# Causal attention: even and odd heads on two row halves of TensorE, score and turned tiles issued in pairs

### Which function is being tuned?

```python
Q1, Q2 = Q[..., :8], Q[..., 8:]            # per head; K likewise
A1 = einsum('bhqd,bhkd->bhqk', Q1, K1) / sqrt(8)
A2 = einsum('bhqd,bhkd->bhqk', Q2, K2) / sqrt(8)
A1, A2 = where(causal, A1, -inf), where(causal, A2, -inf)
attn = softmax(A1) - lam * softmax(A2)
O = einsum('bhqk,bhkd->bhqd', attn, V)     # then RMS norm per head, and O @ Wo
```

### What does the change do?

Even heads now lie on rows 0 to 50 and odd heads on rows 64 to 114 of the query and key tiles, and a matmul reads only its own half, so the zeros in the query tile are gone. Turned tiles and score tiles are cut into 12 jobs a group each. Job n of the turned kind is issued with job n of the score kind of the group two ahead; the two have equal widths and lie on opposite halves. The mask on the diagonal block is added by two matmuls of 64 rows and 64 columns instead of one of 128 rows and 128 columns. Each kind has three PSUM banks (before: two for scores, four for turned tiles), and a job waits until the job three before it has been read out. Blocks of 256 and 128 keys share a bank by two heads, which are read by one exponential. The maxima go back by four DMAs of three rows instead of three DMAs.

```diff
-    units = []
-    for qt in range(J):
-        per = {1: 4, 2: 2}.get(qt + 1, 1)
-        units += [(qt, list(range(i, i + per)), T // per) for i in range(0, 4, per)]
+    T_JOBS = [(0, [0]), (0, [1]), (0, [2]), (0, [3]), (1, [0]), (1, [1]), (1, [2]), (1, [3]),
+              (2, [0, 2]), (2, [1, 3]), (3, [0, 2]), (3, [1, 3])]
+    S_JOBS = [(3, [1]), (3, [0]), (3, [3]), (3, [2]), (2, [1]), (2, [0]), (2, [3]), (2, [2]),
+              (1, [1, 3]), (1, [0, 2]), (0, [1, 3]), (0, [0, 2])]
+    NJ = len(T_JOBS)
+    IN_SLOT = [range(0, 4), range(4, 8), range(8, 10), range(10, 12)]
+    BANKS = 3
+    AHEAD = 2
+    ROW = 64
...
-        qs = sb("qs", [P, 2, maps, H // 2, 2, T], BF16)
+        qs = sb("qs", [P, 2, maps, H // 2, T], BF16)
...
-        s_psum = ps("s_psum", [P, 2, T], F32)
-        sT_psum = ps("sT_psum", [P, 4, T], F32)
+        s_psum = ps("s_psum", [P, BANKS, T], F32)
+        sT_psum = ps("sT_psum", [P, BANKS, T], F32)
...
-                    for s in range(3):
-                        to = qs[ROWS + s:ROWS + s + 1, par, c, pair:pair + 2, :, :].rearrange("o a b n -> o (a b) n")
-                        sp.dma_start(to, maxT[4 * s:4 * s + 4, g % 2, :]).then_inc(max_stored[g % 2], 16)
+                    for hp in range(2):
+                        r = ROW * hp + HALF
+                        for l in range(2):
+                            own = 6 * hp + 3 * l
+                            sp.dma_start(qs[r:r + 3, par, c, pair + l, :], maxT[own:own + 3, g % 2, :])\
+                                .then_inc(max_stored[g % 2], 16)
...
+                def scores(g, n, k, par):
+                    qt, heads = S_JOBS[n]
+                    c, pair, hp = head_of(g, heads[k])
+                    r = ROW * hp
+                    mm(s_tile(n, k), qs[r:r + HALF, par, c, pair, qt * P:(qt + 1) * P], ks[r:r + HALF, par, c, pair, 0:width(qt)],
+                       start=True, stop=True, skip_group_check=True)
+                def scores_later(n, k, half):
+                    qt, heads = S_JOBS[n]
+                    r, at = ROW * (heads[k] % 2), width(qt) - P + half * ROW
+                    return mm(s_tile(n, k)[:, at:at + ROW], later_w[r:r + ROW, half, :], later_m[r:r + ROW, 0, :],
+                              start=False, stop=True, skip_group_check=True)
+                def turned(g, n, k, par):
+                    kt, heads = T_JOBS[n]
+                    c, pair, hp = head_of(g, heads[k])
+                    r = ROW * hp
+                    mm(t_tile(n, k), ks[r:r + HALF + 3, par, c, pair, kt * P:(kt + 1) * P],
+                       qs[r:r + HALF + 3, par, c, pair, start_q(kt):T], start=True, stop=True, skip_group_check=True)
...
+                def job_pair(b, n, tg, t_par, sg, s_par, first=False):
+                    if not (first and n < BANKS):
+                        pe.wait_ge(prob_ready, NJ * (G * b + tg) + n - BANKS + 1)
+                        pe.sem_inc(st.tick, 1)
+                    pe.wait_ge(s_free, NJ * (G * b + sg) + n - BANKS + 1)
                     pe.sem_inc(st.tick, 1)
+                    for k in range(len(T_JOBS[n][1])):
+                        turned(tg % G, n, k, t_par)
+                        scores(sg % G, n, k, s_par)
+                        for half in range(2):
+                            t_last = turned_later(n, k, half)
+                            s_last = scores_later(n, k, half)
+                    t_last.then_inc(sT_in_psum, 1)
+                    s_last.then_inc(s_in_psum, 1)
...
-                    for i in range(4):
-                        score(n + i, own, gm, kt, i, first=first and kt == 0)
-                        if i in UNIT_AFTER:
-                            some_units(b, par, todo[UNIT_AFTER.index(i):][:1])
+                    for n in IN_SLOT[kt]:
+                        job_pair(b, n, g, par if g < G else 1 - par, g + AHEAD, par if g + AHEAD < G else 1 - par, first)
...
+                        nc.scalar.activation(prob[:, at:at + 2 * len(heads) - 1:2, start_q(kt):T],
+                                             sT_psum[:, n % BANKS, 0:len(heads) * W].rearrange("p (h w) -> p h w", w=W),
+                                             ACT.Exp, scale=SCALE).then_inc(prob_ready, 1)
...
-                        for u in range(quota(s - 1), quota(s)):
-                            unit(NU * G * b + u, u)
+                        for n in IN_SLOT[kt]:
+                            maxima(b, g + AHEAD, n)
```

More of the change, by code:

```diff
@@ L1053, in attention_stage @@
     lead_order = [(x, 0) for x in prepare] + [second.pop(0) for _ in range(3)]
[L1054 to L1057, removed]
+    for u in range(AHEAD * NJ):
+        lead_order.append(("S", u))
+        if u == NJ + 1:
+            lead_order.append(("maxima", 0))
         elif u % 2 == 1 and second:
@@ L1060, in attention_stage @@
     lead_order += second
-    lead_in = [x for x in lead_order if x[0] != "unit"]
+    lead_in = [x for x in lead_order if x[0] != "S"] + [("maxima", 1)]
     NT = len(tensors)
@@ L1090, in attention_stage @@
         va = sb("va", [P, 2, J, H, VP], F32)
-        row_max = sb("row_max", [P, 2, J * 4], F32)
-        max_rest = sb("max_rest", [P, 2, J * 4], F32)
-        max_parts = sb("max_parts", [P, 2, J, 3, 4], BF16)
+        row_max = sb("row_max", [P, 2, J, 2, 2], F32)
+        max_rest = sb("max_rest", [P, 2, J, 2, 2], F32)
+        max_parts = sb("max_parts", [P, 2, J, 2, 2, 3], BF16)
         maxT = sb("maxT", [12, 2, T], BF16)
@@ L1100, in attention_stage @@
         o_allT = sb("o_allT", [P, CW, T], F32)
-        zeros = sb("zeros", [P, J * 4], F32)
-        s_psum = ps("s_psum", [P, 2, T], F32)
-        sT_psum = ps("sT_psum", [P, 4, T], F32)
+        zeros = sb("zeros", [P, J, 2, 2], F32)
+        s_psum = ps("s_psum", [P, BANKS, T], F32)
+        sT_psum = ps("sT_psum", [P, BANKS, T], F32)
         pv_psum = ps("pv_psum", [P, T], F32)
-        ident, ident16, causal_q, causal_k = (consts[k] for k in ("ident", "ident16", "causal_q", "causal_k"))
+        ident, ident16, later_w, later_m = (consts[k] for k in ("ident", "ident16", "later_w", "later_m"))
         scratch = nc.dram_tensor(f"{name}_stack", [2, maps, 2, 2, TERMS, DH, H // 2 * T], BF16, kind="Internal").ap()
@@ L1163, in load_stack @@
                         for g in range(2):
-                            rows = slice(g * HALF, (g + 1) * HALF)
-                            sp.dma_start(qs[rows, par, c, :, g, :],
+                            rows = slice(g * ROW, g * ROW + HALF)
+                            sp.dma_start(qs[rows, par, c, :, :],
                                          scratch[par, c, 0, g].rearrange("t d (i n) -> (t d) i n", n=T))\
@@ L1221, in _ @@
                 for par in range(2):
-                    for c in range(maps):
-                        sp.dma_start(ks[ROWS:ROWS + 3, par, c], w["minus_ones"]).then_inc(fixed_rows, 16)
+                    for hp in range(2):
+                        r = ROW * hp + HALF
+                        sp.dma_start(ks[r:r + 3, par].rearrange("p c h t -> p (c h) t"), w["minus_ones"]).then_inc(fixed_rows, 16)
                 for x, n in lead_order:
@@ L1227, in _ @@
                         store_max(None, 0, n)
+                    elif x == "S":
+                        pass
                     elif x[0] == "project":
@@ L1329, in _ @@
                 mm = nc.tensor.matmul
[L1331 to L1338, removed]
-                    pe.sem_inc(st.tick, 1)
[L1340 to L1346, removed]
-                    last.then_inc(s_in_psum, 1)
@@ L1349, in score, with s_tile @@
[L1349 to L1361, removed]
+                def s_tile(n, k):
+                    qt, heads = S_JOBS[n]
+                    return s_psum[:, n % BANKS, k * width(qt):(k + 1) * width(qt)]
@@ new lines, in turned_later @@
+                def turned_later(n, k, half):
+                    kt, heads = T_JOBS[n]
+                    r, at = ROW * (heads[k] % 2), half * ROW
+                    return mm(t_tile(n, k)[:, at:at + ROW], later_w[r:r + ROW, 2 + half, :], later_m[r:r + ROW, 1, :],
+                              start=False, stop=True, skip_group_check=True)
+                def job_pair(b, n, tg, t_par, sg, s_par, first=False):
[3 more added lines that the diff above has]
+                    pe.wait_ge(s_free, NJ * (G * b + sg) + n - BANKS + 1)
+                    pe.sem_inc(st.tick, 1)
+                    for k in range(len(T_JOBS[n][1])):
[6 more added lines that the diff above has]
+                    s_last.then_inc(s_in_psum, 1)
@@ L1363, in pv, with job_alone @@
+                def job_alone(g, n):
+                    if g > 0 or n >= BANKS:
+                        pe.wait_ge(s_free, NJ * g + n - BANKS + 1)
+                    for k in range(len(S_JOBS[n][1])):
+                        scores(g, n, k, 0)
+                        for half in range(2):
+                            last = scores_later(n, k, half)
```

(90 more changed lines are left out.)

46 lines of the change are left out of this document (21 added, 25 removed).

### What did one profiled run look like?

How to read it: one execution, slowest core, us unless ns; L and a number is a source line. 1 busy time by engine, 2 the same in 40 slices (tenths; PEclk the granted TensorE clock), 3 DMA queues, 4 the chain that set the end, 5 groups by cost and what they waited for, 6 DMA issues and landing times. The chain is left out here.

```text
span 2336.3 us, 39585 instructions
## 1 busy us (share of the span) xinstructions
PE 1729.0 (74%) x10236; PEld 976.5 (42%) x10236; DVE 1337.2 (57%) x2831; ACT 962.3 (41%) x2166; POOL 728.7 (31%) x790
## 2 busy tenths in 40 slices
PE   3293359997999899799951944999955555479998
PEld 3282125554555455455541832444423333234443
DVE  4021236665666566566641213666669999856666
ACT  1151116664665566566610522444421111134444
POOL 1504503342333323233225032101136667511110
PEclk9997569999999999999965976999965555589999
DMA  6122572423243342424261222000000000010000
GB/s 171 50 69 78 113 151 48 84 57 71 57 92 67 65 83 63 79 57 74 53 168 45 67 73 69 19 9 18 18 26 14 27 13 27 19 43 13 18 18 13
DMA packets 169188, 134.26 MB, mean 57 GB/s; under 512 B 15265, under 2 KB 162140, under 8 KB 167100
## 3 DMA queue, kind: packets, MB, share of 16 engines
q1 hardware_dynamic: 164936, 123.88, 23.3%
q0 software_dynamic: 4096, 8.40, 1.2%
HBM read 74.00 MB, written 57.41 MB: 56 GB/s over the span
## 5 line engine op out<-in xcount | busy, mean ns | idle before, releaser
L1540 DVE TENSOR_REDUCE s_row_max<-s_s_psum 128x1 f32<-128x384 f32 (+3 forms) x735 | 452.8, 638 | 229.8 <-PE s_s_psum L1345 219.6
L1469 ACT ACTIVATE s_prob<-s_sT_psum 128x512 f32<-128x512 f32 (+3 forms) x1040 | 398.3, 445 | 235.5 <-PE s_sT_psum L1359 227.6
L1357 PE MATMUL s_sT_psum<-s_qs,s_ks 99*128 99x512 bf16 (+3 forms) x1040 | 293.2, 305 | 37.4 <-issue 24.4
L1343 PE MATMUL s_s_psum<-s_ks,s_qs 96*128 96x128 bf16 (+3 forms) x1070 | 292.7, 306 | 34.3 <-DMA s_ks<-s_stack 15.6
L1359 PE MATMUL s_sT_psum<-causal_k,ident 128*128 128x128 bf16 x1040 | 221.4, 222 | 0.0
L1345 PE MATMUL s_s_psum<-causal_q,ident 128*128 128x128 bf16 x1070 | 212.1, 223 | 0.0
L1730 POOL TENSOR_TENSOR s_weighted<-s_prob,s_kv 128x2048 f32<-128x2048 f32 x33 | 179.3, 5432 | 72.3 <-ACT s_prob L1794 72.3
L1371 PE MATMUL s_pv_psum<-s_prob,s_va 128*32 128x512 f32 (+3 forms) x2072 | 197.7, 447 | 0.0
L194 POOL TENSOR_TENSOR s_var_eps<-s_mean_var,eps 128x4 f32<-128x4 f32 x37 | 7.4, 200 | 577.8 <-DVE s_mean_var L187 577.8
L1343 PEld LDWEIGHTS s_s_psum<-s_ks,s_qs 96*128 96x128 bf16 x1070 | 104.7, 99 | 195.4 <-issue 163.6
L743 PE MATMUL s_u_psum<-s_xT,s_w_up 128*128 128x512 f32 x328 | 170.4, 601 | 3.2 <-DVE s_gated L919 3.2
(11 more groups left out here) (198 smaller groups left out, 3043.4 us busy)
## 6 DMA issues: line engine op xcount, KB each, us to landing
s_stack<-s_parts SPq DMA_DIRECT2D x80, 192.0 KB, 2.8
s_qs<-s_stack SPq DMA_DIRECT2D x40, 384.0 KB, 10.2
s_ks<-s_stack SPq DMA_DIRECT2D x40, 384.0 KB, 11.6
s_stack<-s_parts SPq DMA_DIRECT2D x80, 128.0 KB, 2.8
s_x_in<-x_after SPq DMA_DIRECT2D x38, 256.0 KB, 2.9
s_w<-in_L_ffn_w SPq DMA_DIRECT2D x32, 256.0 KB
x_after<-s_x_out SPq DMA_DIRECT2D x24, 256.0 KB, 3.0
s_xs<-sorted_x SPq DMA_DIRECT2D x46, 128.0 KB, 2.1
```

Of the source, the lines that this page charges most:

```text
L1343: last = mm(out, qs[0:ROWS, par, c, pair, hp, qt * P:(qt + 1) * P], ks[0:ROWS, par, c, pair, 0:W], start=True, stop=True)
L1357: last = mm(out, ks[0:ROWS + 3, par, c, pair, kt * P:(kt + 1) * P], qs[0:ROWS + 3, par, c, pair, hp, q0:T], start=True, stop=True)
L1469: nc.scalar.activation(prob[:, (4 * kt + i) % 8, q0:T], sT_psum[:, i, q0:T], ACT.Exp, scale=SCALE)\
L1540: nc.vector.tensor_reduce(row_max[:, g % 2, 4 * qt + heads[0]:4 * qt + heads[-1] + 1], scores, AX.X, ALU.max)\
```

### How long did it take before?

| what | value |
|---|---|
| time, median of 3 runs | 2338.91 us (2335.02 to 2338.94) |
| profiled execution: its own time | 2338.06 us |
| profiled execution: span | 2336.3 us |
| busy in the span: PE, DVE, ACT, POOL | 1729.0, 1337.2, 962.3, 728.7 us |
| mean granted TensorE clock | 0.852 of full speed |
| row maxima on VectorE (line 1540), whole span | 735 instructions, 452.8 us |
| exponentials on ScalarE (line 1469), whole span | 1040 instructions, 398.3 us |

### What did the forecast say?

TensorE was taken to set the pace of attention, at 12.2 us a group of four heads; 1.1 us off each of 65 groups gives about 70 us, so 2269 us, range 2190 to 2350.

### Faster or slower?

Run time went up by 2.5%.

| | before | after |
|---|---|---|
| time, median | 2338.93 us (4 runs) | 2395.96 us (2388.8 to 2405.38, 4 runs) |
| ratio to before, 95% interval | | 1.025 (1.0208 to 1.0293) |
| profiled execution: own time, span | 2338.06, 2336.3 us | 2388.8, 2387.0 us |
| granted TensorE clock, whole span | 0.852 | 0.800 |
| granted TensorE clock, 560 to 1060 us (attention in both) | 0.98 | 0.83 |

The change made the kernel slower by 57 us. Counted from its first turned tile on, 64 groups of attention took 820.7 us before (at a granted clock of 0.97) and 861.0 us after (0.84). Of these 40 us, 18 lie in the 28 groups behind the first edge that follow a projection (340.9 to 358.6 us), 14 in the seven edges (143.0 to 156.9 us) and 8 in the two groups behind each edge, 14 in all (174.0 to 182.4 us).

The account below looks back on a forecast made before the run.

Parts of the forecast that it names:

- The overlap of the row halves: Attention scores on TensorE: if the halves overlap, main matmuls fall from 4.4 to 2.2 us a group, masks cost 1.0 us.
- I take 1.1 us off a group: Attention groups: net saving taken from TensorE's gain of 0.3 to 3.1 us; 65 groups give about 70 us.
- VectorE paces the first half of a group: Attention group: four longest reductions, 2.8 us, packed into the first quarter; VectorE paces the first half, TensorE the rest.
- The batch edge "stays": Edge of a batch, 15.5 us with PE busy for 6.5 at clock 0.70: moves the same stack bytes and stays.
- The strongest way to the other side: Attention scores: halves do not overlap, 64-column masks cost 0.045 us; 1.0 us more a group, about 2404 us.

Follow-up runs that it names:

- both moves on the DMA queue: Changed kernel with the stack load divided in two and the six part writes of a projected tensor behind the group's four maxima stores: 2351.85 us, 1.0057.

### Why was the prediction wrong?

The main cause of the 57 us is TensorE's clock. From 560 to 1060 us, inside attention in both kernels, the granted clock fell from 0.98 to 0.83, a mean of the two levels of 1.2 and 2.4 GHz (0.50 and 1.00) that the engine changed between. It fell as the shortened work left the engine idle for up to 2 us near the start of the groups that follow a projection. Of 28 such groups, the four that ran at 1.00 took 11.5 us on average and the ten below 0.8 took 13.6 us; before, all ran at 1.00 and took 12.2 us. With the stack load divided in two and the maxima stores ahead of the part writes, the kernel took 2351.85 us at 0.88; filling its pauses with matmuls by zero weights, which only add work, brought 0.95 and 2299.18 us, 53 us less. The Trainium skill, "TensorE: Matmul & The Clock Gate", section "A second HAM failure mode: psum-queue depth-cycling", describes small idle gaps between groups of matmuls that cycle through PSUM banks, and a clock that swings between its two levels with them; this case's traces agree, with 1.00 in one group and 0.75 in the next at equal work.

**The overlap of the row halves: right.** The prediction took TensorE to gain 0.3 to 3.1 us a group, depending on how far the matmuls on the two halves overlap. A turned and a score tile of 512 columns with their masks passed in 0.29 us after and in 0.56 us before, and at full clock TensorE is busy 8.7 us in a projecting group, where it was busy 11.7 to 11.9 us. That is the upper end of the range.

**"I take 1.1 us off a group": wrong, and this step failed.** It multiplied a saving at full clock by 65 groups, to 70 us, and put a change of the clock at nothing: the full group before from which it was worked out ran at 1.00. After, a group with a projection in it takes 11.64 us at 1.00 and 13.90 us at 0.75, against 12.3 us before. The 0.7 us gained at full clock is less than the 1.6 us lost at the lower one.

**VectorE paces the first half of a group: wrong in kind.** The prediction expected four long row-maximum reductions on VectorE, packed into the first quarter, to hold TensorE back. The wait is there, in the place forecast, but it is a wait for a chain and not for throughput. With reductions over 128 keys instead of up to 512 (289 instead of up to 683 ns each) the time fell only from 2396 to 2383 us and the 2 us stall stayed; in the groups read of both runs the first exponential ended it, 0.38 us ahead of the pair. A copy on ScalarE, a subtraction on VectorE and a second copy, which end the projection of the group before, stand in front of that exponential; three banks let three pairs go in 0.8 us, and the fourth waits. Before, the same chain was over by the time a fifth turned tile needed a bank back, with four banks and other work between. Moving the projection a quarter of a group earlier, on top of both moves on the DMA queue, gained 28 us. The Trainium skill, "TensorEngine Tiling (Array Packing)", section "PSUM Bottleneck", warns that tiling speeds up TensorE but not the reading of PSUM; the trace agrees that a reader of PSUM ended the wait, but by what stood in front of it, not by its speed.

**The batch edge "stays": wrong, for a smaller part.** The last group of a batch, with what follows it, grew from 25.4 to 27.7 us at one edge, and behind the other edge the wait for the maxima store grew from 1.36 to 6.71 us. The stack load in two halves took 34 us off the changed kernel, but 25 us off the kernel before as well, so 9 us of the difference went with it. Seven edges with the divided load still took 141.7 us in the changed kernel and 130.9 us in the kernel before, and with the fill 139.2 us; what keeps them longer stays open.

**The strongest way to the other side: wrong way, near time.** It had the halves not overlap, at 2404 us. They overlap; 2396 us came by the clock, and that the two times lie close is luck.

Both moves on the DMA queue and the fill together gave 2299.18 us, below the 2313.46 us of the kernel before with the divided load. This suggests that the overlap is worth something once the clock holds; how much stays open, since the fill costs work itself, and neither the fill nor the order of the stores was tried on the kernel before. Four banks for the turned tiles in the changed kernel were not tried either. Why some groups of a run keep 1.00 behind a stall of 2 us and others lose it behind a shorter one was not settled.

### What carries over to other kernels?

A saving on an engine that was busy throughout is not a saving of time until it is known what fills the gap: price the work at both clock levels, and look for the wait that the shortened work will no longer cover. Follow that wait back through what its reader does first before it is put down to the reader's speed; shortening one reader showed the difference here. Where a wait needs two readers, look up when each was done: the one that the profile names need not be the one that ended it. And give every repair to the kernel before as well: 25 of the 34 us that the divided load gained were no part of the change.

### What did the runs show of the hardware?

- Matmuls on opposite 64-row halves into different PSUM banks ran side by side: two of 512 columns passed in 0.23 us, two of 64 columns in 0.03 us, with the weight loads hidden.
- Matmuls by zero weights, put where the engine waited, raised the granted clock of 500 us from 0.88 to 0.95 and shortened the kernel by 53 us.
- Groups of all but equal work took 8.74 us of TensorE's time at a granted clock of 1.00 and 11.60 us at 0.75. In the first a pause of 1.95 us left the clock at 1.00; in the second, behind a pause of 1.51 us ending at 731.98, it was 0.50 from 734 to 740 us.
- Four small stores of three rows needed 2.79 us to issue and, behind up to 3.5 MB of transfers issued earlier, 11.5 us from the start of issuing to the matmul they released.
